# Reordering the expert tail and shortening the row-maximum lead (18 to 16 steps) in an adaLN attention and expert block

### What does this kernel compute?

```python
sa, ca, ga, sb, cb, gb = modulation of c            # ga, gb kept at least 0.25 from zero
h = layernorm(x) * (1 + ca) + sa
proj = h @ w_in + b_in                               # q, k, v; 16 heads of 8
attn = softmax(q k^T / sqrt(8)) @ v
x = x + ga * (attn @ w_out + b_out)
h = layernorm(x) * (1 + cb) + sb
probs = softmax(h @ gate_w.T + gate_b)
_, topi = top_k(probs, 2); cw = einsum(onehot(topi, 8), probs[..., :2])
for e in range(8):
    t = relu(h @ w1[e] + b1[e]); t = relu(t @ w2[e] + b2[e]); t = t @ w3[e] + b3[e]
    out += cw[..., e:e+1] * t
x = x + gb * out
```

### What does the change do?

`AHEAD` falls from 18 to 16, and with it the transpose of round 1's maxima moves from turn 0 to turn 1 of the attention loop. In the tail, the following move: GpSimd takes `rstd` of group 3 ahead of the third layer's scaling of visit 4 and of `split_rows(2)`; VectorE takes `reciprocals(3)` ahead of `residual(2)` and `ln_norm` of group 3 one visit earlier; TensorE takes batch 0's gate transposes ahead of the first `spread_sums`, and `project_out(3)` at (2, 0) instead of (1, 1); ScalarE's copies follow; batch 1's routing is spread over visits 4, 5 and 6 and its transposes come one visit later, at 7. No instruction is added or dropped.

```diff
-    AHEAD = 18
+    AHEAD = 16
@@ GpSimd
             split_weights(3)
             rstd_of(GB, G)
-            weights(4)
+            split_weights(4)
+            rstd_of(GB + 1, G)
+            scale_last(4)
+            weights(5)
             split_rows(GB)
-            rstd_of(GB + 1, G)
-            weights(5)
+            weights(6)
             split_rows(GB + 1)
-            for v in range(6, VISITS):
+            for v in range(7, VISITS):
                 weights(v)
@@ ScalarE, attention
-                if j == 0:
+                if j == 1:
                     rows_of_max(1)
@@ ScalarE, visits
             hidden1(0, 0)
+            gate_columns(0)
             hidden1(0, 1)
             for s in range(VISITS):
                 if s + 1 < VISITS:
                     hidden1(s + 1, 0)
                 hidden2(s, 0)
-                if s == 0:
-                    gate_columns(0)
-                if s == 2:
-                    modulate(GB, G, free_bank(GB), 3, 4)
+                if s == 5:
+                    route_exponent(1)
+                if s == 7:
+                    gate_columns(1)
                 if s + 1 < VISITS:
                     hidden1(s + 1, 1)
                 hidden2(s, 1)
+                if s == 2:
+                    modulate(GB, G, free_bank(GB), 3, 4)
                 if s == 3:
                     modulate(GB + 1, G, free_bank(GB + 1), 3, 4)
-                if s == 4:
-                    route_exponent(1)
-                if s == 6:
-                    gate_columns(1)
@@ VectorE, visits
                 if s >= 1:
                     weigh(s - 1, 0)
                 if s == 0:
+                    reciprocals(GB + 1)
                     residual(GB)
                 if s == 1:
                     normalise(GB + 1)
                 if s == 2:
                     residual(GB + 1)
-                if s == 3:
-                    ln_norm(x2, GB + 1, G)
-                if s == 5:
-                    route_first(1)
+                if s == 6:
+                    route_second(1)
                 if s + 1 < VISITS:
                     split_h1(s + 1, 1)
+                if s == 1:
+                    ln_norm(x2, GB, G)
                 if s >= 1:
                     weigh(s - 1, 1)
-                if s == 0:
-                    reciprocals(GB + 1)
-                if s == 1:
-                    ln_norm(x2, GB, G)
+                if s == 2:
+                    ln_norm(x2, GB + 1, G)
                 if s == 4:
                     route_logits(1)
                 if s == 5:
-                    route_second(1)
+                    route_first(1)
@@ TensorE, visits
+            gate_transposes(0)
             spread_sums(GB)
...
                     if (s, j) == (0, 0):
                         project_out(GB)
-                    if (s, j) == (0, 1):
-                        gate_transposes(0)
                     if (s, j) == (1, 0):
                         spread_sums(GB + 1)
                     if (s, j) == (2, 0):
+                        project_out(GB + 1)
                         xn_transposes(GB, G, free_bank(GB))
-                    if (s, j) == (1, 1):
-                        project_out(GB + 1)
...
-                    if (s, j) == (6, 0):
+                    if (s, j) == (7, 0):
                         gate_transposes(1)
```

### What does the profiler show before the change?

How to read it: one execution, slowest core, us unless ns; L and a number is a source line. 1 busy time by engine, 2 the same in 40 slices (tenths; PEclk the granted TensorE clock), 3 DMA queues, 4 the chain that set the end, 5 groups by cost and what they waited for, 6 DMA issues and landing times.

```text
span 471.0 us, 9850 instructions
## 1 busy us (share of the span) xinstructions
PE 427.7 (91%) x3598; PEld 168.2 (36%) x3598; DVE 393.9 (84%) x523; ACT 358.1 (76%) x552; POOL 155.9 (33%) x318
## 2 busy tenths in 40 slices
PE   2798699999999999999999999999999796979996
PEld 1443122222222222222222222222344554656663
DVE  4879499999999999999999999999765573767474
ACT  1552598989999899898998989899687663648682
POOL 5805867221323121412121212121153234615330
PEclk9986599999999999999999999999999897989999
DMA  6134003113122132230321312200000331326433
GB/s 152 27 45 65 2 6 38 22 25 37 17 32 27 21 37 38 27 53 9 38 40 25 38 17 31 34 12 5 5 5 8 108 122 49 123 64 181 122 132 97
DMA packets 26298, 22.77 MB, mean 48 GB/s; under 512 B 8788, under 2 KB 21114, under 8 KB 26250
## 3 DMA queue, kind: packets, MB, share of 16 engines
q1 hardware_dynamic: 23434, 21.12, 22.1%
q0 software_dynamic: 2528, 0.43, 0.6%
q10 hardware_dynamic: 288, 0.59, 0.5%
HBM read 13.33 MB, written 1.11 MB: 31 GB/s over the span
## 4 chain that ended last, share of the span: by engine, by line
DVE 51%; PE 35%; POOL 5%; issue 4%; ACT 2%; DMA 1%; SPq 0%; ACTq 0%; POOLq 0%
DVE tile_max L754 45%; PE ps L1071 6%; PE ps L1170 5%; PE ps L1146 4%; PE ps L1156 4%; PE ps L1057 4%; PE ps L1039 3%; PE ps L985 2%; DMA x_sb<-in_L_attn_qkv_dram 1%; PE ps L975 1%; DVE neg_max L761 1%; PE ps L1121 1%; PE ps L1113 1%; PE ps L1167 1%; DVE xn L747 1%
## 5 line engine op out<-in xcount | busy, mean ns | idle before, releaser
L754 DVE TENSOR_REDUCE tile_max<-ps 128x2 f32<-128x1024 f32 x256 | 295.9, 1216 | 13.5 <-PE ps L1039 13.5
L637 ACT ACTIVATE probs<-ps 128x1024 f32<-128x1024 f32 x341 | 264.9, 808 | 38.5 <-PE ps L1057 33.1
L1071 PE MATMUL ps<-probs,VS 128*9 128x256 f32 x2048 | 143.3, 383 | 0.0
L1057 PE MATMUL ps<-QS,KS 51*128 51x512 bf16 x512 | 135.8, 386 | 2.6 <-DVE bout_bc L853 1.1
L1039 PE MATMUL ps<-KS,QS 48*128 48x512 bf16 x512 | 121.4, 393 | 10.1 <-DVE tile_max L754 3.9
L1071 PEld LDWEIGHTS ps<-probs,VS 128*9 128x9 f32 x2048 | 39.5, 89 | 79.3 <-issue 51.2
L431 POOL DMA_DIRECT2D QS<-max_rows x64 | 35.6, 558 | 86.7 <-ACT max_rows L615 86.7
L1057 PEld LDWEIGHTS ps<-QS,KS 51*128 51x128 bf16 x512 | 33.8, 94 | 67.1 <-issue 34.5
L1039 PEld LDWEIGHTS ps<-KS,QS 48*128 48x128 bf16 x512 | 25.7, 93 | 75.9 <-DVE tile_max L754 46.1
L816 DVE TENSOR_TENSOR h_parts<-h1T,h_parts 128x512 fp32r<-128x512 f32 x32 | 25.5, 799 | 32.6 <-ACT h_parts L675 32.4
L421 POOL TENSOR_TENSOR max_parts<-neg_max,zeros 128x8 bf16<-128x8 f32 x32 | 6.3, 196 | 124.4 <-DVE neg_max L761 124.4
(11 more groups left out here) (125 smaller groups left out, 335.0 us busy)
## 6 DMA issues: line engine op xcount, KB each, us to landing
q_parts<-cw_rows_dram SPq DMA_DIRECT2D x16, 512.0 KB, 3.8
w<-in_L_ffn_w_dram SPq DMA_DIRECT2D x32, 64.0 KB, 2.3
attnT<-o_sb SPq DMA_DIRECT2D x126, 8.0 KB
KS<-k_parts SPq DMA_DIRECT2D x30, 48.0 KB
QS<-q_parts SPq DMA_DIRECT2D x30, 48.0 KB
x_sb<-in_L_attn_qkv_dram SPq DMA_DIRECT2D x4, 256.0 KB, 5.4
QS<-max_rows POOLq DMA_DIRECT2D x64, 3.0 KB, 2.0
w3s<-in_L_ffn_w_dram SPq DMA_DIRECT2D x16, 64.0 KB, 1.9
```

Source lines behind the costliest of these rows:

```text
L637: nc.scalar.activation(probs[:, first % NH:first % NH + wide, :], ps[:, bank:bank + wide, :], ACT.Exp, scale=SCALE).then_inc(probs_rdy, wide)
L754: nc.vector.tensor_reduce(tile_max[:, (i // KT) % 4, i % KT, :], ps[:, bank:bank + 2, :], AX.X, ALU.max).then_inc(tile_done, 1)
L1057: mm(ps[:, ST0 + h % 3, :], KS[r:r + ROWS, slot, kt * P:(kt + 1) * P], QS[r:r + ROWS, slot, half * HALF:(half + 1) * HALF], start=True, st ...
L1071: ins = mm(ps[c * 32:c * 32 + D + 1, AV, 0:QW], VS[:, 2 * n + a, kt, 0:D + 1], probs[:, (2 * i + a) % NH, q * QW:(q + 1) * QW], start=(kt ...
```

### How fast was the old version?

| stretch (us of the span) | what runs | PE busy | DVE busy | granted clock |
|---|---|---|---|---|
| 30 to 50 | projections, first row maxima | 14.79 of 20 | 16.50 | 0.74 |
| 50 to 360 | attention | 300.53 of 310 | 290.94 | 0.99 |
| 375 to 390 | visits, group 3's chain | 13.10 of 15 | 10.81 | 0.91 |
| 390 to 400 | visits, group 3's chain | 7.01 of 10 | 3.23 | 0.66 |
| 400 to 410 | visits | 10.00 of 10 | 6.47 | 1.00 |
| 410 to 420 | visits, batch 1's routing | 5.82 of 10 | 6.20 | 0.83 |
| 420 to 460 | visits | 40.00 of 40 | 26.18 | 1.00 |

### What was expected?

VectorE's row maxima (one per 1.16 us) were taken to bound the attention loop, TensorE the visits. 477 + 15 (loop) - 13 (visits) = 479, put at 478 us; range 467 to 486 us.

### What happened to the run time?

Slower: a run takes 0.76% more time than it did.

The kernel after takes 478.54 us, the median of 20 runs (476.18 to 483.17); the kernel before takes 475.52 us in 20 runs on the same chips (472.68 to 480.22). The ratio is 1.0076, with a 95% interval of 1.0044 to 1.0107: slower by 3.6 us by the ratio and 3.0 us by the medians, inside 1%.

A forecast was written before the change was run, and what follows sets the result against it.

The forecast's parts named there:

- a sum that rose by 2 us: Whole kernel: 477 us plus 15 lost in the attention loop minus 13 gained in the visits, 479, put at 478 us.
- The loop: Attention loop: with a lead of 16, about 18 rounds lose 0.8 us each on VectorE, some 15 us in all.
- The visits' gain: Expert visits: 11.1 us of TensorE waits and about 6 us of low clock go, 4 come back: gain 13 us.
- The start of the loop: Loop's start: the 4.5 us hole closes, but round 2's transpose waits for GpSimd, busy until about 60 us.
- little won: Loop's start: net effect of the closed 4.5 us hole and the later wait at round 2's transpose is small.
- After the last maximum: Behind the loop's last row maximum: TensorE's work is the same, with no time difference entered in the sum.

### Why the time came out as it did, and what the prediction had right and wrong

The change has two halves that nearly cancel, and the measured +0.76% is their remainder. In the profiled executions the attention loop ended 15.0 us later, because VectorE stood idle for row scores in two rounds of three, and the part behind the attention took 14.6 us less, because TensorE's waits between the expert visits went. With the moves among the expert visits alone the kernel took 462.5 us against 475.3 us (ratio 0.9698, interval 0.9612 to 0.9785); with the lead of the row maxima cut from 18 to 16 alone it took 495.3 us (ratio 1.0381, interval 1.0296 to 1.0465). Forecast were 478 us, from a sum that rose by 2 us; measured were 478.5 us, a rise of 3.0 us by the medians. That the number came so close is in part luck: the visits gave 1.6 us more than forecast, and 2.9 us that were not forecast were lost between the loop's end and the last attention output.

**The loop was the step that counted, and it was right.** The prediction held that the attention loop is bound by VectorE's row maxima, that the chain from a round's last maximum to the next row scores behind it in TensorE's order takes about 2 us (join, four small operations of GpSimd to 1.29 us, transpose, fill), and that a lead of 16 leaves one tile of 1.16 us ahead of the transpose in two rounds of three: 18 rounds at 0.8 us, 15 us in all. In the trace 19 rounds have a hole of 0.64 or 0.86 us on VectorE, 14.4 us in all. Small waits of 0.35 us that are there before and after went from twelve to ten, so that VectorE's idle time before row maxima between 60 and 350 us rose from 4.1 to 17.9 us, and the last maxima were joined 15.0 us later. Two runs show that this is a threshold in the chain's latency: with the visits' moves and the lead at 17 the idle time was 4.2 us and the kernel took 459.2 us, and with GpSimd's parts 1.1 us later on top of that it was 19.6 us and 482.1 us. That a chain shortened by as much would bring the lead of 16 under the threshold was not tried. A page of the Trainium skill, "PSUM — Partial Sum Buffer", in the section "Engine vs sequencer instructions", says that the queues of ScalarE, VectorE and GpSimd are strictly first in, first out, and that matmuls start in program order. The traces agree: row scores whose bank was free stood behind a transpose that waited 0.70 us.

**The visits' gain was right, a little too cautious.** Foreseen were 11.1 us of waits and 6 us of low granted clock, of which 4 us should come back as other waits: 13 us. The 6 us count the low clock over whole stretches of 15, 10 and 10 us, those in which TensorE stood still included; over its busy time in them alone (13.1, 7.0 and 5.8 us) it is an estimated 4.6 us. Measured were 14.6 us, from 108.5 to 93.9 us behind the last attention output. Of the old waits 0.4 us is left, a new one of 1.8 us came in for a weight split, and the granted clock was 1.00 all through from 375 to 420 us, where three stretches of before had 0.91, 0.66 and 0.83. So 2.2 us were left or came back, not 4. The gain of the moves is measured as a whole and not move by move. The Trainium skill says on its page "TensorE: Matmul & The Clock Gate", section "Part 1: The HAM clock gate", that a gate on this clock follows how busy TensorE was shortly before. In the visits the trace agrees: 0.66 over the 10 us in which TensorE waited 4.8 us for the layernorm, and 1.00 once that wait was gone.

**The start of the loop was told wrongly.** The prediction had the 4.5 us in which VectorE waits there for row scores close, with the gain lost again at the transpose of round 2's maxima, for which GpSimd would come too late from its residual gates and inputs. Neither happened. The hole stayed: it was 4.17 us, with 1.78 us of new holes ahead of it and one of 1.67 us behind it gone. TensorE still came to round 1's transpose before GpSimd was through with the residual gates (it waited 1.5 us for the parts, against 3.5 in before), and then 0.4 us for ScalarE's copy of those rows ahead of round 0's first attend. At round 2's transpose it waited 0.9 us, but GpSimd had ended its other work at 60.2 us and itself waited 0.5 us for VectorE's join: that is one of the loop's 19 holes and has nothing to do with the gates. The net, little won, was right (6.5 us of idle time before row maxima between 44 and 62 us, 5.9 after); the way to it was wrong.

**After the last maximum the work was the same, but not its time.** The prediction took TensorE's work behind the last maximum, up to the last attention output, as unchanged, and so put its time at no difference. It took 29.3 us in the kernel after and 26.4 us in the profiled run of before: the granted clock was 0.60 and 0.55 in the first 8 us and 1.00 in before's (1.00 is TensorE's 2.4 GHz and 0.50 its 1.2 GHz; a value between is the mean of a stretch). TensorE waited 2.8 us for the reciprocals of the softmax sums there, against 0.6 us; the wait follows the lead (0.6 us with 18, 1.7 with 17, 2.8 with 16). It adds nothing to the stretch itself, as TensorE went on 1.17 us behind the join of the last maxima in both kernels: the 2.9 us lie in how fast the same work ran. Nor does the wait alone account for the clock: with the visits' moves alone it was 0.6 us and the clock still fell, to 0.74 and 0.50, and the stretch took 31.1 us. So what lets the clock fall there is open. In the seven profiled kernels other than before the stretch took 29.3 to 33.8 us. The runs of before differ in their clock too, those near 473 us with a mean granted clock of 0.963 over the span and those near 479 us with one of 0.949; where in the span they lose it is not recorded. So the 2.9 us may belong to the spread between runs as well as to the change.

**A remedy fell.** It seemed that moving each transpose behind the next row scores would keep the lead of 16 and lose the holes. It did not: with the transpose moved alone VectorE still idled 14.5 us and ScalarE waited 14.6 us for the transposed rows, ahead of its exponentials (475.4 us in all, 3 us less than the kernel after), and with ScalarE's copy moved as well TensorE waited 12.2 us at the transposes and 4.3 us at the attends (479.6 us). So the place of the transpose is not the whole cause: once it was moved, the wait for it turned up at ScalarE's copy, and once that was moved too, on TensorE. The rows share a PSUM bank with the attention output. The Trainium skill, page "PSUM — Partial Sum Buffer", section "PSUM bank collisions raise a hardware error", asks that use by two engines be ordered by bank and quadrant and not by address. No run here shows what happens without that order; the 7.8 us for the output's copy are what keeping it cost here.

### What carries over to other kernels?

Where a fixed program order puts an instruction that waits for a long chain ahead of the ones that feed the bounding engine, count the feed already issued ahead of it, in the bounding engine's time, and compare it with the chain's latency. Above that the lead is free to shrink; one tile below it, two rounds of three paid here. When a change bundles a lead with reorderings elsewhere, measure each alone: here the visits' moves with a lead of 17 take 459.2 us against 475.3, while the bundle with 16 looks like a change that does nothing.

### What did the runs show that was not expected?

The granted clock behind the last maximum differs between profiled kernels that have the same instructions in the same order there. Two stretches of 4 us of before, then two with the visits' moves alone, which leave this part as it was (the clock is the last column but two):

```profile
336.00:340.00 4.00, 3.11 (x34) 2.33 (x34) 3.26 (x6) 1.66 (x3) 0.80 (x4) 1.00 0.00 0
340.00:344.00 4.00, 4.00 (x48) 1.80 (x40) 1.40 (x6) 3.05 (x6) 1.10 (x2) 1.00 0.01 1
...
337.00:341.00 4.00, 3.01 (x15) 2.54 (x15) 2.82 (x5) 1.98 (x3) 0.80 (x4) 0.74 0.01 2
341.00:345.00 4.00, 4.00 (x29) 1.49 (x31) 0.80 (x2) 0.51 (x2) 0.00 (x0) 0.50 0.00 0
```

TensorE waited 0.6 us for the reciprocals in both. From the last maximum to the last attention output the first took 26.4 us and the second 31.1: 4.7 us, more than the whole measured effect of the change. One profile of each does not show whether this is spread between runs or not.
